# Second graph layer: weight tiles of even and odd features, transposed back with a step of two

## The edit

Layer 2's two weight tiles per source tile were features 0 to 127 and 128 to 255. Now tile f holds the features f, f + 2, f + 4, ..., read from the same buffers `hhi` and `h_rest` with a step of two fp32 words. PSUM bank f therefore collects the even or the odd features. The transposes write their 128 columns back with the same step of two, in both the ordinary and the last group, so that all later steps see the features in their usual order. The numbers and sizes of all instructions stay as they are.

```diff
@@ -192,6 +179,9 @@
         def final(t):
             return ps[:, (2, 3, 6, 7)[t], 0:D]
 
+        def half(f):
+            return bass.DynSlice(f, P, step=KD)
+
         def in_psum(at, shape):
             flat = ps[:, 1, at:at + shape[0] * shape[1]]
             return flat.rearrange("p (a b) -> p a b", a=shape[0])
@@ -828,14 +818,13 @@
                 for j in range(JB):
                     for f in range(KD):
                         for part in (hhi, h_rest):
-                            at = f * P
-                            mm(acc2_t(q, f), part[:, JB * b + j, at:at + P],
+                            mm(acc2_t(q, f), part[:, JB * b + j, half(f)],
                                hi[:, b % PARTS, j * GW:(j + 1) * GW],
                                start=b == 0 and j == 0 and part is hhi, stop=False, skip_group_check=True)
                 pe.wait_ge(lo_ready, K1 + k + 1)
                 for j in range(JB):
                     for f in range(KD):
-                        ins = mm(acc2_t(q, f), hhi[:, JB * b + j, f * P:(f + 1) * P],
+                        ins = mm(acc2_t(q, f), hhi[:, JB * b + j, half(f)],
                                  lo[:, b % PARTS, j * GW:(j + 1) * GW], start=False, stop=False,
                                  skip_group_check=True)
                 ins.then_inc(parts_free, 1)
@@ -861,7 +849,7 @@
                 for f in range(KD):
                     pe.wait_ge(turned_in, g + 1 + f)
                     for t in range(TILES):
-                        ins = nc.tensor.transpose(final(t)[:, f * P:(f + 1) * P],
+                        ins = nc.tensor.transpose(final(t)[:, half(f)],
                                                   turned[:, f, t * P:(t + 1) * P], eye[:])
                         if f == KD - 1:
                             ins.then_inc(turned_back, 1)
@@ -870,7 +858,7 @@
                 pe.wait_ge(turned_in, g + 1)
                 for t in range(TILES):
                     for f in range(KD):
-                        ins = nc.tensor.transpose(acc2(q, t)[:, f * P:(f + 1) * P],
+                        ins = nc.tensor.transpose(acc2(q, t)[:, half(f)],
                                                   turned[:, f, t * P:(t + 1) * P], eye[:])
                 ins.then_inc(turned_back, 1)
```

## The program it belongs to

```python
h = relu(layernorm(x))
x = x + relu(adj @ (max(sign(h), 0) @ sign(weight).T))         # layer 1
h = relu(layernorm(x))
head = (adj > 0) / max(sqrt(sum((adj > 0)**2, -1)), 1e-12)
inc = adj + head
x = x + (inc @ h) / sum(inc, -1)                               # layer 2
```

## Where the time went without the edit

| | |
|---|---|
| Time, median of 3 runs | 2453.26 us (2452.43 to 2453.34) |
| Time of the profiled execution | 2453.39 us |
| Span of the profiled execution | 2451.7 us |
| Granted TensorE clock | 1.00 |
| TensorE matmuls (PE) | 2428.0 us busy, 99%, 14,704 instructions |
| TensorE weight loads (PEld) | 2169.1 us busy, 88%, 14,704 instructions |
| VectorE (DVE) | 2248.9 us busy, 92% |
| ScalarE (ACT) | 1501.8 us busy, 61% |
| GpSimd (POOL) | 1255.6 us busy, 51% |
| DMA | 601.66 MB, mean 245 GB/s |

### Its profile

The page is one execution under the profiler, slowest core; times in us unless marked ns, Lnnn a source line. Parts: engine busy times, 40 slices in busy tenths (PEclk is TensorE's granted clock), DMA queues, the critical chain, the costliest instruction groups (busy, mean ns, idle before and its releaser), DMA issues.

```text
span 2451.7 us, 40040 instructions
## 1 busy us (share of the span) xinstructions
PE 2428.0 (99%) x14704; PEld 2169.1 (88%) x14704; DVE 2248.9 (92%) x3648; ACT 1501.8 (61%) x1572; POOL 1255.6 (51%) x540
## 2 busy tenths in 40 slices
PE   7999999999999999999999999999999999999999
PEld 4999999999999999978888888888888888888887
DVE  5999999999999999999999999999999999999996
ACT  5899999999999999844334344334433434433443
POOL 3000000000000000089888898888888888888887
PEclk9999999999999999999999999999999999999999
DMA  7889888888988888987666666666666666656662
GB/s 265 297 294 301 300 300 300 298 300 298 300 299 300 297 299 298 328 295 231 203 202 212 196 214 208 197 218 204 210 206 202 212 196 210 211 197 218 199 206 94
DMA packets 204245, 601.66 MB, mean 245 GB/s; under 512 B 18384, under 2 KB 66832, under 8 KB 204048
## 3 DMA queue, kind: packets, MB, share of 16 engines
q1 hardware_dynamic: 152080, 545.59, 67.1%
q10 hardware_dynamic: 51968, 53.52, 6.7%
HBM read 574.36 MB, written 24.67 MB: 244 GB/s over the span
## 4 chain that ended last, share of the span: by engine, by line
PE 96%; ACT 1%; DVE 1%; DMA 1%; issue 1%; POOL 0%; ACTq 0%; DVEq 0%; SPq 0%; POOLq 0%
PE ps L832 38%; PE ps L778 19%; PE ps L784 19%; PE ps L838 19%; ACT hi_ring L300 1%; PE ps L873 1%; DMA x_group<-x_t 0%; PE ps L738 0%; ACT inc_ring L305 0%; DMA inc_ring<-x_t 0%; PE ps L746 0%; DVE h_group L493 0%; POOL h_lo L283 0%; DVE ps L660 0%; DVE inc_ring L666 0%
## 5 line engine op out<-in xcount | busy, mean ns | idle before, releaser
L289 POOL TENSOR_TENSOR lo_ring<-inc_ring,hi_ring 128x1024 fp32r<-128x1024 f32 x512 | 1233.6, 2411 | 1162.5 <-ACT hi_ring L421 1156.6
L421 ACT ACTIVATE hi_ring<-inc_ring 128x1024 fp32r<-128x1024 f32 x512 | 543.6, 1062 | 838.3 <-PE ps L838 640.3
L832 PE MATMUL ps<-hi_ring,h_high 128*128 128x512 f32 x2044 | 796.8, 390 | 2.1 <-ACT hi_ring L421 2.1
L832 PE MATMUL ps<-hi_ring,xw_and_ones 128*128 128x512 f32 x2044 | 795.4, 389 | 0.0
L666 DVE TENSOR_TENSOR inc_ring<-adj_ring,ps 128x512 f32<-128x512 f32 x1024 | 658.2, 685 | 83.0 <-POOL lo_ring L289 81.2
L501 DVE TENSOR_TENSOR lo_ring<-adj_ring,hi_ring 128x1024 fp32r<-128x1024 f32 x512 | 626.2, 1226 | 55.4 <-ACT hi_ring L300 53.8
L660 DVE SCALAR_TENSOR_TENSOR ps<-adj_ring,ps 128x512 f32<-128x512 f32 x1024 | 659.5, 690 | 0.4 <-DVE ps L559 0.2
L300 ACT ACTIVATE hi_ring<-adj_ring 128x1024 fp32r<-128x1024 f32 x512 | 537.4, 1053 | 69.0 <-PE ps L784 60.9
L778 PE MATMUL ps<-xw_and_ones,hi_ring 128*128 128x258 f32 x4096 | 577.3, 283 | 0.0
L784 PE MATMUL ps<-xw_and_ones,lo_ring 128*128 128x258 f32 x4096 | 573.0, 282 | 0.0
L838 PE MATMUL ps<-lo_ring,h_high 128*128 128x512 f32 x2044 | 547.0, 389 | 0.7 <-POOL lo_ring L289 0.6
(11 more groups left out here) (81 smaller groups left out, 329.2 us busy)
## 6 DMA issues: line engine op xcount, KB each, us to landing
adj_ring<-adj_packed SPq DMA_DIRECT2D x1024, 512.0 KB, 4.4
x_group<-x ACTq DMA_DIRECT2D x16, 512.0 KB, 8.7
x_scratch<-x_group ACTq DMA_DIRECT2D x16, 512.0 KB, 6.6
x_group<-x_scratch ACTq DMA_DIRECT2D x16, 512.0 KB, 5.1
hlo_scratch<-h_lo ACTq DMA_DIRECT2D x15, 512.0 KB, 4.8
out<-x_group ACTq DMA_DIRECT2D x15, 512.0 KB, 5.4
xw_and_ones<-hlo_scratch ACTq DMA_DIRECT2D x7, 1024.0 KB, 10.0
inc_ring<-x_t SPq DMA_DIRECT2D x8, 512.0 KB, 5.2
```

What stands on the lines that cost most here:

```text
L289: nc.gpsimd.tensor_tensor(lo[:, s, :], inc[:, s % INCS, :], hi[:, s, :].bitcast(F32), ALU.subtract).then_inc(lo_ready, 1)
L421: nc.scalar.activation(hi[:, b % PARTS, :], inc[:, b % INCS, :], ACT.Copy).then_inc(hi_ready, 1)
L832: mm(acc2_t(q, f), part[:, JB * b + j, at:at + P], hi[:, b % PARTS, j * GW:(j + 1) * GW], start=b == 0 and j == 0 and part is hhi, stop=Fa ...
```

## Timing with the edit

Change in run time: +1.6%.

| | before | changed |
|---|---|---|
| Time, median of 4 runs each | 2452.91 us (2452.43 to 2453.34) | 2492.98 us (2490.89 to 2495.27) |
| Time of the profiled execution | 2453.39 us | 2490.89 us |
| Span of the profiled execution | 2451.7 us | 2489.1 us |
| Granted TensorE clock | 1.00 | 1.00 |

The changed kernel is slower: ratio 1.0164, 95% interval 1.0146 to 1.0181, or 40 us.

A forecast was written before the change was run, and what follows sets the result against it. The prediction took layer 2 to be bound by TensorE. With weight loads at 0 us, transposes under 0.5 us and 0.1 us allowed in the tail, it summed 2453.26 + 0.2 to about 2453.5 us, range 2451.5 to 2465.

The forecast's parts named there:

- TensorE bounds layer 2, and nothing else moves: Layer 2: the chain of waits runs through TensorE's matmuls almost alone; VectorE, ScalarE and GpSimd do exactly what they did.
- The weight load stays hidden: 0 us: Layer 2's 6,132 weight tile reads, now one fp32 word in two, stay hidden behind the running matmul: 0 us.
- The bound of 114 ns for a load, from layer 1: Layer 1's L778 matmuls: a load costs at most about 114 ns, at half rate 228 ns, about layer 2's present pitch.
- The transposes: under 0.5 us: Strided PSUM writes of 120 transposes on the path: at most 0.03 us a group, 15 groups; tail allowed 0.1 us.
- The named way to a slower kernel: Layer 2's strided weight read shows in the pitch: 4 ns on 6,144 matmuls, 25 us, 2478 us; slower had chance 0.23.

## Review

### Why the prediction was wrong

The forecast was no change, 2453.5 us with a range to 2465 us; measured were 2492.98 us, ratio 1.0164 (1.0146 to 1.0181).

**The main cause.** Layer 2 reads its weight tiles from SBUF with a step of two words, and such a load slows the matmul whose moving operand is read beside it. The spacing of layer 2's matmuls rose from 226.7 to 233.3 ns (2.72 to 2.80 us on the chain for the twelve of a batch), and 6,144 times 6.7 ns are 41 us, against 40 measured. With a moving operand that reads one column 512 times over, layer 2 took the same with contiguous weights (2399.8 us in all) and with strided ones (2399.5 us), in both with 217.5 ns from matmul to matmul: the step is free when the moving stream fetches nothing new. So the price belongs to the pair, not to the load alone. That the two reads get in each other's way is the plainest reading of this; how they would (a bank, a line, an arbiter) no run shows.

**TensorE bounds layer 2, and nothing else moves.** Right. Before and after, TensorE waited in layer 2 for about 3 us in all, and the other engines did the same work. That is also why 6.7 ns a matmul came through to the end in full.

**The weight load stays hidden: 0 us.** This is the step that failed. The forecast asked whether a slower load fits behind a matmul, found that it does, and took "it fits" for "it is free". That it fits is true, and more so than claimed: with weights read at a step of four words the load's record was 309 ns, longer than the distance between two matmuls, and the spacing rose only to 235 ns. But a load that fits can still slow the stream that it runs beside. In the changed kernel the load's record grew by 5 ns (188 to 193), the spacing by 6.7.

The profile of the kernel before held the hint. The granted clock is 1.00, that is 2.4 GHz, and a matmul of 512 columns took 226.7 ns where layer 1's of 258 took about 120. The 254 columns between them cost 0.42 ns each, one clock of 2.4 GHz. At that rate 512 columns are 213.3 ns, so 13 ns of every spacing in layer 2 had no owner, with nothing waited for, and so had 12 to 13 ns in layer 1, where 258 columns are 107.5 ns. With one moving column 9 of the 13 were gone (226.7 to 217.5 ns) with contiguous weights too, 55 us of the old time. So most of the surplus hangs on how the moving operand is read. Whether it is the same effect as that of the step, only smaller, no run shows, as none streamed without weight loads. The forecast compared the load to the slot and never asked what made the slot longer than its columns.

The Trainium skill bears on this in two places. Its page TensorE: Matmul & The Clock Gate, in its section Step-by-step: what each phase is for, says that TensorE has two independent read ports and that "Loading the next tile's weights doesn't steal SBUF read bandwidth from the running matmul." The runs disagree: with the next tile's weights read at a step of two the running matmul takes 6.7 ns more, and the measurement decides. The Trainium skill's page SBUF — State Buffer, in its section Door 1: The DMA port swizzle, tells of lines of 16 bytes, read at full speed as long as two words in a row fall into one. For the length of a load the runs agree with this: 188 ns contiguous, 193 ns with a step of two fp32 words, 309 ns with a step of four. For the kernel's time they don't: the step of two cost four fifths of what that of four did (39 and 49 us).

**The bound of 114 ns for a load, from layer 1.** The forecast divided one line's 19% of the chain by its 4,096 matmuls, took the 114 ns for the most that a load can occupy, and doubled them to 228 ns for a load at half the rate. The bound was mis-sized: matmuls of layer 1 are 120 ns apart, as a piece of the chain of the kernel before shows:

```profile
500.00 0.96 PE ps L778 x8
```

The line's share is 19.4%, 476 us, which at 120 ns each is an estimated 3,960 of its 4,096 matmuls: the chain passes through other engines during the rest, and a share of it must not be divided by the whole count. Doubled, 120 ns are 240 ns, more than layer 2's spacing of 227, so with the right size the forecast's own bound no longer said that the load costs nothing. And the argument from it, that a strided load in layer 2 would cost at most the difference to the slot, was the wrong model: with a step of four the load's record grew by 121 ns and the spacing by 8. With layer 1's own weights strided the kernel took 2467.9 us against 2454.9, 1.6 ns a matmul.

**The transposes: under 0.5 us.** Right. Eight took 0.87 us before and after, the two in the tail 0.45 and 0.46 us. With strided weights and contiguous transposes the kernel took 2493.8 us, the same as with both strided; with contiguous weights and strided transposes it took 2453.3 us, ratio 0.9996 (0.9987 to 1.0006) to the kernel before. The Trainium skill, in PSUM — Partial Sum Buffer, Specifications (TRN2), gives lines of 8 bytes there and warns that any access that isn't contiguous slows matmuls; for these fp32 transposes of 128 columns, 109 ns apart either way, nothing of it is seen.

**The named way to a slower kernel.** The forecast named two ways in which the strided weight read could show in the spacing: a load too slow to hide, or a load that competes with the moving read. The first was wrong, as even a record of 309 ns hid nearly all its length; the second is what the runs support. It was priced at 4 ns a matmul (2478 us), and it was 6.7. It had too small a chance and lay beyond the range.

**What stays open.** Why the same step costs 6.7 ns in layer 2 and 1.6 ns in layer 1. The two differ in the buffers, in the length of the moving rows (512 and 258 words), in where these begin, and in what else goes on (the DMA engines are busy for 0.89 of the time in layer 1 and for 0.64 in layer 2); none of these was tried by itself. The kernel with one moving column also makes all 512 columns alike, so it shows that the price hangs on the moving stream having words of its own to fetch, and doesn't part the fetching from the words' being different; that the price is one of reading is the plainest reading of it, as the changed operand is itself only another read pattern. The last 4 ns above 213.3 with one moving column have no owner either. The kernels with a step of four, with layer 1's weights strided and with one moving column ran once each; their times may be off by about 2 us, as single runs of the kernel before are, which changes none of these readings.

### What to carry to other kernels

A weight load that hides behind its matmul need not be free: compare the spacing of matmuls on the chain with their columns over the granted clock, and take what is left over as something that the access patterns of the operands can change, in either direction. When a permuted order of weights is wanted, permute at the store, which happens once (15 of ScalarE's stores took 92 ns more each, off the path, and the kernel 2453.3 us), and not at the weight read, which happens for every matmul (6,144 reads, 40 us). A loss of a few ns in each of thousands of instructions shows in no list of waits; it is seen by dividing a piece of the chain by its count.

### What the runs showed of the hardware

- Weight tiles of 128 x 128 fp32r read beside a moving stream of 512 columns: 226.7 ns from matmul to matmul with contiguous weights, 233.3 ns with a step of two words, 235 ns with a step of four. With a moving operand of step zero: 217.5 ns, contiguous or with a step of two.
- The record of such a load: 188, 193 and 309 ns for steps of one, two and four words. At 309 ns it is longer than the spacing of the matmuls, and still overlaps them.
- In layer 1, with 258 moving columns and a spacing of about 120 ns, a step of two cost 1.6 ns a matmul, though the load's record grew by 9 ns.
- An fp32 transpose of 128 columns writes PSUM with a step of two words in the same time as contiguously: 0.87 us for eight.
- A ScalarE copy of 128 x 1024 fp32 to fp32r that reads SBUF with a step of two took 1139 ns instead of 1047.
